# State-space layer and quantised feed-forward on 8 cores: where TensorE's projections stand among its token transposes, and when those blocks are evicted

## The diff under test

Order on TensorE, place of the evictions, one more bank.

- TensorE: before, a step's projection was cut in three parts (6, 5 and 5 of 16 blocks of the contraction), with one block of misc work behind the first part and one behind the second. After, the whole projection comes first and then both blocks.
- The blocks of a chunk are put in other steps: dh 8 and 9 two token blocks each, dh 10 only B and C's first piece, dh 11 and 12 two token blocks each, dh 13 B and C's second piece (before: one, two, one and B/C, two, two, B/C).
- ScalarE: the token blocks were evicted around the decays of the next step's first four states; all blocks are now evicted at the end of ScalarE's step, after the decays of the next step's first eight states and the carry.
- Start: the projection of step 1 goes into the bank of y, so that the one of step 2 waits for the step size of step 0 only; the step size of step 2 stands behind scan 2 of step 0, not scan 3.
- The 16 leftover weight slices of stage 2 stand one unit later.

```diff
--- before.py
+++ after.py
@@ -311,15 +311,10 @@
     for c in range(NCH):
         k0 = c * ND
         if c + 1 < NCH:
-            misc_at(k0 + 8, 1, ("x", c + 1, 0))
-            misc_at(k0 + 9, 0, ("x", c + 1, 1))
-            misc_at(k0 + 9, 1, ("x", c + 1, 2))
-            misc_at(k0 + 10, 0, ("x", c + 1, 3))
-            misc_at(k0 + 10, 1, ("bc", c + 1, 0))
-            misc_at(k0 + 11, 0, ("x", c + 1, 4))
-            misc_at(k0 + 11, 1, ("x", c + 1, 5))
-            misc_at(k0 + 12, 0, ("x", c + 1, 6))
-            misc_at(k0 + 12, 1, ("x", c + 1, 7))
+            for dh, slot, key in ((8, 0, 0), (8, 1, 1), (9, 0, 2), (9, 1, 3), (11, 0, 4), (11, 1, 5),
+                                  (12, 0, 6), (12, 1, 7)):
+                misc_at(k0 + dh, slot, ("x", c + 1, key))
+            misc_at(k0 + 10, 0, ("bc", c + 1, 0))
             misc_at(k0 + 13, 0, ("bc", c + 1, 1))
     misc_at(4 * ND - 2, 0, ("w", 0))
     for k in range(NK):
@@ -400,7 +395,7 @@
     first_of[NK] = len(slices)
     slices += sums
     assert len(sums) == 16 and not rounds
-    slice_of = {6 + 2 * i: first_of[NK] + i for i in range(16)}
+    slice_of = {7 + 2 * i: first_of[NK] + i for i in range(16)}
     WM = 46
     V2 = 48
 
@@ -746,13 +741,16 @@
             out=ybf.rearrange("p (t d) -> p t d", t=2)[:, :, b * 128:(b + 1) * 128],
             in_=y_ps.rearrange("p (t d) -> p t d", t=2), func=AF.Copy).then_inc(s_ye, 1)
 
+    def x_bank(k):
+        return y_ps if k == 1 else x_ps
+
     def act_softplus(e, k, step):
         sp_ = spt[k % 2]
         if step == 0:
             e.wait_ge(s_xp, k + 1)
             if k >= 2:
                 e.wait_ge(s_dt, k - 1)
-            e.activation(out=sp_, in_=x_ps, func=AF.Abs).then_inc(s_ab, 1)
+            e.activation(out=sp_, in_=x_bank(k), func=AF.Abs).then_inc(s_ab, 1)
         elif step == 1:
             e.wait_ge(s_ab, k + 1)
             e.activation(out=sp_, in_=sp_, func=AF.Exp, scale=-1.0).then_inc(s_se, 1)
@@ -943,13 +941,9 @@
                 r_scaled(c - 1, dh - 5)
             if dh in (8, 9) and c + 1 < NCH:
                 x_norm(c + 1, dh - 8)
-            if (k, 0) in at_step and at_step[k, 0][0] != "bc":
-                act_evict(e, at_step[k, 0])
             if k + 1 < NK:
                 for n in range(4):
                     act_decay(e, k + 1, 0, n)
-            if (k, 1) in at_step and at_step[k, 1][0] != "bc":
-                act_evict(e, at_step[k, 1])
             if dh in (1, 2) and c >= 1:
                 y_scale(c - 1, dh - 1)
             if dh in (5, 6) and c >= 1:
@@ -965,10 +959,10 @@
             if k < NK - ND:
                 act_carry(e, k)
             for slot in range(2):
-                if (k, slot) in at_step and at_step[k, slot][0] == "bc":
+                if (k, slot) in at_step:
                     act_evict(e, at_step[k, slot])
-                    if slot == 0:
-                        act_bc_store(e, c + 1)
+            if dh == 13 and c + 1 < NCH:
+                act_bc_store(e, c + 1)
         act_y(e, NK - 1)
         p = NCH - 1
         y_rstd(p)
@@ -1129,7 +1123,7 @@
                 e.wait_ge(s_a, 16 * (k - 2))
                 e.wait_ge(s_a0, k - 2)
                 e.wait_ge(s_dtx, k - 2)
-            e.scalar_tensor_tensor(out=dtb[k % 3], in0=x_ps, scalar=0.0,
+            e.scalar_tensor_tensor(out=dtb[k % 3], in0=x_bank(k), scalar=0.0,
                                    in1=spt[k % 2], op0=ALU.max, op1=ALU.add).then_inc(s_dt, 1)
 
         def scan(k, j):
@@ -1196,7 +1190,7 @@
             for k in range(NK):
                 for j in range(4):
                     scan(k, j)
-                    if j == (1 if k else 3) and k + 2 < NK:
+                    if j == (1 if k else 2) and k + 2 < NK:
                         step_size(k + 2)
                     fill(k, j)
                     if j not in PGS[k]:
@@ -1523,12 +1517,12 @@
         c, dh = divmod(k, ND)
         if lo == 0:
             e.wait_ge(s_wxl[k % 2], 16 * (k // 2 + 1))
-            if k >= 1:
-                e.wait_ge(s_dt, k)
+            if k >= 2:
+                e.wait_ge(s_dt, k if k >= 3 else 1)
             if dh == 0:
                 evicted(e, ("x", c, 7))
         for dc in range(lo, hi):
-            mm = e.matmul(x_ps, wxt[k % 2][:, dc * 128:(dc + 1) * 128],
+            mm = e.matmul(x_bank(k), wxt[k % 2][:, dc * 128:(dc + 1) * 128],
                           xlt[c % 2][:, dc * TC:(dc + 1) * TC],
                           start=(dc == 0), stop=(dc == ND - 1))
         if hi == ND:
@@ -1583,19 +1577,13 @@
                     e.wait_ge(s_me, last)
                 pe_ysum(e, k - 1)
             if k + 3 < NK:
-                pe_xproj(e, k + 3, 0, 6)
-            if (k, 0) in at_step:
-                if k >= 1:
-                    e.wait_ge(s_ye, k)
-                pe_misc(e, at_step[k, 0])
-                last = misc[at_step[k, 0]] + 1
-            if k + 3 < NK:
-                pe_xproj(e, k + 3, 6, 11)
-            if (k, 1) in at_step:
-                pe_misc(e, at_step[k, 1])
-                last = misc[at_step[k, 1]] + 1
-            if k + 3 < NK:
-                pe_xproj(e, k + 3, 11, ND)
+                pe_xproj(e, k + 3, 0, ND)
+            for slot in range(2):
+                if (k, slot) in at_step:
+                    if slot == 0:
+                        e.wait_ge(s_ye, k)
+                    pe_misc(e, at_step[k, slot])
+                    last = misc[at_step[k, slot]] + 1
         e.wait_ge(s_me, last)
         e.wait_ge(s_dt, NK)
         pe_unit1(e, 0, 0)
```

## The program it belongs to

```python
# x: [8, 2048, 2048]; one batch element per core
x = x + _layernorm(ssm(_layernorm(x)))          # stage 1, the one that is changed
x = x + _layernorm(ffn(_layernorm(x)))          # stage 2: two quantised linear layers, GELU

def ssm(x):                                     # D_INNER = 2048, N = 16 states
    x_proj = einsum('bld,ed->ble', x, W_xproj)  # W_xproj: [2048 + 32, 2048]
    dt = softplus(x_proj[..., :2048])
    B_ssm, C_ssm = x_proj[..., 2048:2064], x_proj[..., 2064:]
    A = -exp(A_log)
    # for each token t:
    h = exp(dt_t[..., None] * A) * h + dt_t[..., None] * B_t[:, None, :] * x_t[..., None]
    y_t = einsum('bdn,bn->bd', h, C_t) + D * x_t
```

## Where the time went without the edit

| what | before |
|---|---|
| median of 3 runs | 3835.83 us (3696.58 to 4019.95) |
| the profiled execution | 3725.19 us |
| span of its slowest core (core 5) | 3723.7 us |
| all cores | 3703.6 to 3723.7 us |
| PE, DVE, ACT, POOL busy | 93%, 74%, 59%, 53% of the span |

### Its profile

One profiled execution on the slowest core, in us unless ns is written; L12 is line 12 of the kernel. 1 busy time (PEld: TensorE's weight loads), 2 busy tenths in 40 slices (PEclk: granted clock), 3 DMA queues, 4 the chain that ended last, 5 costly groups with the idle time before them and its releaser, 6 DMA issues.

```text
span 3723.7 us, 58539 instructions; the slowest of 8 cores (3703.6 to 3723.7 us)
## 1 busy us (share of the span) xinstructions
PE 3470.1 (93%) x17412; PEld 2311.1 (62%) x17412; DVE 2771.0 (74%) x3001; ACT 2195.0 (59%) x4174; POOL 1962.8 (53%) x1605
## 2 busy tenths in 40 slices
PE   7999998999989879888779999999999999999998
PEld 6887887888878778777754444444444444444443
DVE  4989989999999999999988777777777433334342
ACT  4988878878788888888876577777761000000000
POOL 4988989989899898999961222222210000000000
PEclk8888788887987999999989999999999999999999
DMA  6868556565655666656678787888879665665651
GB/s 205 243 197 234 181 195 179 179 195 188 198 178 168 202 192 198 191 176 209 203 276 276 240 258 256 261 274 286 285 233 280 170 142 147 166 162 136 162 156 51
DMA packets 339226, 756.49 MB, mean 203 GB/s; under 512 B 187616, under 2 KB 196448, under 8 KB 293600
## 3 DMA queue, kind: packets, MB, share of 16 engines
q1 hardware_dynamic: 314448, 645.52, 57.4%
q0 software_dynamic: 24080, 106.97, 9.5%
q10 hardware_dynamic: 384, 0.26, 0.0%
HBM read 577.28 MB, written 118.75 MB: 187 GB/s over the span
## 4 chain that ended last, share of the span: by engine, by line
PE 60%; DVE 17%; issue 9%; ACT 9%; DMA 3%; POOL 2%; DVEq 0%; ACTq 0%; SPq 0%; POOLq 0%
PE pb L1651 24%; PE pb L1625 21%; PE pb L1531 8%; DVE pb L1150 8%; DVE hcb L1170 5%; ACT pb L771 5%; PE pb L1546 4%; PE pb L1513 2%; POOL ub L1384 2%; DMA wsl<-w2t 1%; DVE hcb L1150 1%; DVE bnst L1079 1%; ACT wsl L698 1%; PE pb L1506 1%; DMA bbf<-bc_s 1%
## 5 line engine op out<-in xcount | busy, mean ns | idle before, releaser
L1384 POOL TENSOR_TENSOR ub<-dxt,bbf 128x1024 f32<-128x1024 f32 x512 | 1206.8, 2389 | 65.5 <-DMA bbf<-bc_s 56.6
L1531 PE MATMUL pb<-xlt,wxt 128*128 128x256 f32 x4096 | 1020.1, 409 | 22.7 <-DVE dtb L1132 21.8
L1531 PEld LDWEIGHTS pb<-xlt,wxt 128*128 128x128 f32 x4096 | 828.9, 206 | 156.0 <-issue 33.9
L771 ACT ACTIVATE pb<-dtb,appT 128x255 f32<-128x255 f32 x2048 | 852.9, 463 | 115.3 <-DVE pb L1150 73.9
L1625 PE MATMUL pb<-w1s,xq1t 128*128 128x512 fp8e4 x4096 | 884.7, 379 | 2.2 <-ACT w1s L1000 2.2
L1651 PE MATMUL pb<-w2s,xq2t 128*128 128x512 fp8e4 x4096 | 884.2, 379 | 0.0
L1150 DVE TENSOR_TENSOR_SCAN pb<-pb,ub 128x1024 f32<-128x1024 f32 x355 | 813.8, 2292 | 54.1 <-ACT pb L771 16.4
L1546 PE MATMUL pb<-identT,hcb 128*128 128x128 f32 x4064 | 592.5, 311 | 179.5 <-DVE hcb L1170 178.8
L1625 PEld LDWEIGHTS pb<-w1s,xq1t 128*128 128x128 bf16 x4096 | 400.8, 98 | 485.0 <-issue 2.7
L1651 PEld LDWEIGHTS pb<-w2s,xq2t 128*128 128x128 bf16 x4096 | 400.8, 98 | 483.3
L1546 PEld LDWEIGHTS pb<-identT,hcb 128*128 128x128 f32 x4064 | 554.4, 162 | 217.4 <-issue 211.2
(11 more groups left out here) (109 smaller groups left out, 2659.9 us busy)
## 6 DMA issues: line engine op xcount, KB each, us to landing
wxt<-wxpt SPq DMA_DIRECT2D x128, 1024.0 KB, 7.1
wsl<-w1t SPq DMA_DIRECT2D x72, 1024.0 KB, 7.5
wsl<-w2t SPq DMA_DIRECT2D x64, 1024.0 KB, 7.6
gp<-w2t SPq DMA_DIRECT2D x128, 512.0 KB, 5.4
g_s<-gb SPq DMA_DIRECT2D x256, 256.0 KB, 4.1
gp<-g_s SPq DMA_DIRECT2D x128, 512.0 KB, 5.1
w1r<-w1t POOLq DMA_DIRECT2D x112, 512.0 KB, 5.9
tok<-x SPq DMA_DIRECT2D x32, 1024.0 KB, 8.7
```

The costliest lines, as they stand in the source:

```text
L771: e.activation(out=a_ps[g % 2][:, n * TC + 1:(n + 1) * TC], in_=dtb[k % 3][:, 1:TC], func=AF.Exp, scale=app[:, dh * NST + s:dh * NST + s + ...
L1384: e.tensor_mul(ub[:, at_:at_ + 4 * TC].rearrange("p (n t) -> p n t", n=4), dxt[k % 2].unsqueeze(1).to_broadcast([128, 4, TC]), bbf[:, j * ...
L1531: mm = e.matmul(x_ps, wxt[k % 2][:, dc * 128:(dc + 1) * 128], xlt[c % 2][:, dc * TC:(dc + 1) * TC], start=(dc == 0), stop=(dc == ND - 1))
```

## Expected

VectorE was taken to bound stage 1, TensorE the steps the change touches. The terms -35 - 3 + 23 + 5 = -10 us on the profiled 3725 us gave 3715 us, 8 times in 10 between 3650 and 3820 us.

## Timing with the edit

The edit cost 1.4% of the run time.

The changed kernel is slower: 3746.78 and 3747.66 us against 3696.58 and 3697.67 us of the kernel before, a ratio of 1.0135 (95% interval 1.0092 to 1.0179). On a second chip it was 1.0128 (1.0080 to 1.0176). The medians over all runs, 3810.17 and 3766.75 us, hold runs in which one die was slowed, and say less.

A forecast was written before the change was run, and what follows sets the result against it.

The forecast's parts named there:

- -35 us of waits removed: Steps with B and C: most of VectorE's 41.2 us in 15 waits for a late step size goes, 35 us saved.
- -3 us at the start: Start of stage 1: the freed bank saves some 3 us more.
- +23 us of TensorE's hand-overs: 28 paired steps: two hand-overs add about 1.6 us each step, 45 us of TensorE time, 23 us reaching VectorE.
- +5 us of ScalarE's late step: Paired steps: the sum of y waits for ScalarE's step end; ScalarE's late start of the next step adds about 5 us.
- below 2%: Whole kernel: no change beyond 2%, chance 0.74; faster by over 2% 0.14, slower by over 2% 0.12.
- The factor of one half: Paired steps: about half of TensorE's 45 us reaches VectorE, as the projection has slack before softplus needs it.
- The way to the other side: 28 paired steps: late softplus costs VectorE 3 us each, 84 us more, 10 us saved, about 3800 us; slower by over 2%: 0.12.

## Review

### Why the prediction was wrong

The forecast was 3715 us against a profiled 3725 us, a gain of 10 us from -35 us of waits removed, -3 us at the start, +23 us of TensorE's hand-overs and +5 us of ScalarE's late step. The kernel became 1.35% slower, about 50 us. The time of 3747 us lies inside the forecast's range of 3650 to 3820 us, and the change is below 2%, as said; but the sign was wrong, and with it the sum. The wait that was to go didn't go, and the hand-overs that replaced it cost more than they had been given.

**The main cause.** The transposed token blocks were interleaved with a projection that doesn't depend on them, and the projection hid their evictions. With the whole projection ahead of both blocks, and the evictions at the end of ScalarE's step, the end of a step is a serial chain: projection, and then, on the one bank that y and the blocks share, block, eviction, block, eviction, sum of y. In step dh 9 of one chunk TensorE waits 0.94 and 1.26 us in it, ScalarE 1.23 and 0.97 us, and ScalarE's next softplus and decays start 3.4 us late, so that VectorE waits 1.96 us for its step size. Away from the 0.81 level of the clock the six steps concerned take 93.8 us a chunk where they took 86.0. With TensorE's order and the places of eviction put back, the new places of the blocks among the steps and the new start kept (and 16 weight slices, which ScalarE makes behind stage 1, back in their place), they take 86.1 us and the kernel 3703.73 us, level with the kernel before. Six chunks at 7.8 us and the first at about 3.5 us (96.1 us, against 92.6 us with the start alone changed; up to 2.3 us of it may belong to those places of the blocks) make 50 us. The last step size of the changed kernel comes 51 us later (mean of the cores) than in the kernel with the changed start alone, 1915.8 against 1864.4 us. The start gives 6 us back, which leaves 44 of the 50 us by which the kernel is slower; the other 6 us aren't placed.

**Where in the chunk.** 4.1 of the 7.8 us fall in step dh 9 and 2.1 in dh 13, the step with B and C's second piece. The prediction put nothing on the steps with B and C, where TensorE and ScalarE now wait for each other, too: ScalarE 3.3 us for each piece, TensorE 1.0 us behind it. Part of the loss runs over the clock. The changed kernel spends 8.9 us of the six steps at half the clock, mostly in dh 8 and 9, and the kernel before 2.6 us. The prediction had no such term. At that level 16 transposes took 3.65 us and not 1.94, so by an estimate the additional 6 us at it cost TensorE about 3 us; how much of that reaches VectorE stays open. Stretches of the changed kernel with no more than 5.4 us at half the clock still take 92.0 us.

**The wait that should have gone.** The prediction took VectorE's 41.2 us of waits for softplus as the price of projections cut by B and C, and counted 35 us as saved. Half was right: the projection did come in time, ScalarE's wait for it fell from 53.8 to 4.8 us (60 us to the end of the stage). But softplus also needs ScalarE, which was now held by the evictions at the end of its step, and VectorE's wait came to 56.9 us in 38 parts. This step failed: a wait has a last link, and taking away the one that ends last brings up the next. The 35 us weren't there to be saved either, once the clock was high. The waits that the prediction read, 3.63 us in one step of chunk 0 among them, stood in stretches at 0.81. In the kernel before VectorE waits 6.8 us a chunk for softplus in such stretches and 2.0 us in those at the higher clock, 14 us for seven chunks. With the start alone changed and a clock mostly near 1, a core waited 20.7 us there over the whole stage.

**The hand-overs.** The prediction named them (two per pair, 28 pairs) and put 1.6 us on each pair, 45 us of TensorE, of which half would reach VectorE. Measured were 86.7 us of TensorE's waits for the evictions of pairs, 3.1 us per pair (1.8 us ahead of the second block, 1.3 us behind it), and 13.6 us behind B and C, 100.3 us in all. This size failed because a hand-over isn't only the eviction and a signal: TensorE also waits until ScalarE comes to it in program order. In step dh 8 of chunk 5 that is 4.33 us, since ScalarE's eviction stands behind a carry that waits 2.13 us for a product of VectorE. The factor of one half came out near, by luck: 14.3 us of such waits a chunk stand beside 7.8 us of loss. Its reason, slack of the projection ahead of softplus, isn't what the trace shows, as the same hand-overs hold ScalarE. With the second block of each pair left out, 4.6 of the 7.8 us a chunk came back, up to 2.4 us of it the block's own transposes.

**The way to the other side.** The prediction's route to a slower kernel was this mechanism, ScalarE late with softplus after its evictions, 3 us in each of 28 pairs, and it is what happened: the measured 50 us, all put on the pairs, are 1.8 us each. ScalarE's late step had been given only 5 us in the sum; VectorE's waits for softplus alone grew by 5.4 us in each chunk.

**Neither half of the reorder is harmless.** With TensorE's new order and early evictions the steps take 94.4 us, no less than with late ones; on one core ScalarE then waits 127.7 us for blocks in mid-step. With the old order and late evictions they take 100.0 us. Only with both put back is the loss gone.

**The start** had the right sign and was undersized: the third step size comes at 61.0 us, not 66.8 us, 6 us against the 3 us forecast.

**What the bank has to do with it.** That y and the blocks share a bank makes each hand-over a wait in both directions. The Trainium skill, "PSUM — Partial Sum Buffer", section "PSUM bank collisions raise a hardware error", says that two engines may not access the same bank in the same 32 partitions at once, even at different columns. No run here shows that; it is why y was not moved into the free half of the projection's bank as an experiment, and a kernel with y in a bank of its own wasn't tried. How much of the loss the shared bank makes, beside ScalarE's program order, is therefore not shown.

### What to carry to other kernels

Where two engines pass a buffer to and fro, put independent work between the passes, in pieces: 2.3 us of projection between block and next block hid an eviction of 0.6 us and its signals at no cost. Before a reorder that brings an operand earlier, list what else its consumer needs, and ask whether the move delays that: here softplus got its projection in time and its engine late. Compare stretches at one granted clock; otherwise the profiled executions (21.6 us apart) understate what the faster runs show (50 us).

### What the runs showed of the hardware

The granted clock in these steps had a level of 0.81 and one of 0.50 beside the full one. The level of 0.81 lasted for whole stretches, differently by core and run. In the kernel before, the window 943 to 964 us of core 5 is full at 0.81:

```profile
943.00:964.00 21.00, 21.00 (x118) 19.01 (x118) 16.07 (x15) 15.86 (x37) 16.89 (x15) 0.81 0.55 200
```

The Trainium skill, "TensorE: Matmul & The Clock Gate", section "Part 1: The HAM clock gate", describes a limit to 13/16 of the clock (0.8125) once three cores of a die run dense matmuls; the trace agrees in the level. The same six steps grow by 6.6 us with it in the kernel before (86.0 to 92.6, 20 stretches) and by 10.8 us in the changed one (93.7 to 104.5, two stretches). Whether the changed kernel is granted the full clock more often because its TensorE is less busy stays open: it had 0 and 2 of 48 stretches at the low level and the kernel before 20, but the kernels with the order of before and the new start had 4 and 0, and the three with only one half put back or one block left out 23 to 27.

The level of 0.50, 1.2 GHz, came after waits of TensorE. After 4.33 us and 1.26 us of waiting in step dh 8 (with one block of 0.63 us between), the changed kernel's window from 1389 to 1391 us had it, and the first half of the sum of y took 3.65 us, against 1.94 us for the same 16 transposes one step later:

```profile
1389.00:1391.00 2.00, 1.83 (x9) 1.86 (x10) 1.82 (x2) 1.82 (x6) 1.80 (x4) 0.50 0.00 0
```

The kernel before has the level in the same step, behind a wait of 2.72 us (core 5, first its sum of y, then a window), but next to none of it in the steps behind (0.2 us in the mean in dh 9, where the changed kernel has 3.2 us):

```profile
1387.06 2.72 PE L1546 MATMUL pb<-identT,hcb 128*128 128x128 f32 x16 [2.72 <-DVE hcb L1170]
...
1388.00:1390.00 2.00, 2.00 (x13) 2.00 (x10) 2.00 (x2) 1.53 (x4) 1.07 (x3) 0.51 0.24 98
```
